# Down weights as 128 and 48 rows in two loads, and the sums of seven batches on GpSimd inside the tile loop

**Trace summary.** One profiled execution on the slowest core, in us unless ns is written; L12 is line 12 of the kernel. 1 busy time (PEld: TensorE's weight loads), 2 busy tenths in 40 slices (PEclk: granted clock), 3 DMA queues, 4 the chain that ended last, 5 costly groups with the idle time before them and its releaser, 6 DMA issues.

```text
span 796.0 us, 9721 instructions
## 1 busy us (share of the span) xinstructions
PE 516.2 (65%) x2410; PEld 303.6 (38%) x2410; DVE 412.1 (52%) x1240; ACT 159.3 (20%) x364; POOL 178.5 (22%) x264
## 2 busy tenths in 40 slices
PE   0225193859574848476528959889888988888600
PEld 0111042425241414142213536556555655655300
DVE  7516152685868686858364513333333333333398
ACT  0000032323231323232311212222222222222100
POOL 0022000023141414050541500000034326042240
PEclk9999985655565666555557989999999999999955
DMA  3069613145455555450514549989999999999820
GB/s 95 28 146 389 189 37 61 36 89 216 80 215 91 202 104 205 85 211 2 212 53 158 185 171 284 281 278 278 291 324 324 304 307 336 321 302 307 302 79 26
DMA packets 70236, 151.28 MB, mean 190 GB/s; under 512 B 9777, under 2 KB 44594, under 8 KB 68922
## 3 DMA queue, kind: packets, MB, share of 16 engines
q1 hardware_dynamic: 53554, 99.06, 43.0%
q0 software_dynamic: 15504, 50.87, 16.8%
q10 hardware_dynamic: 1152, 1.05, 0.4%
HBM read 92.52 MB, written 58.23 MB: 189 GB/s over the span
## 4 chain that ended last, share of the span: by engine, by line
PE 35%; DVE 19%; DMA 18%; issue 14%; POOL 5%; SPq 4%; ACT 4%; DVEq 0%; POOLq 0%
PE ps L1060 11%; DMA XR<-tok_rows 11%; PE pt L1075 6%; DVE acc L859 4%; DVE mx L604 3%; PE pav L930 3%; POOL tok_rows L402 3%; ACT XT L478 3%; PE pt L916 3%; DMA YG<-mt 3%; PE pj L1053 2%; PE ps L896 2%; DMA parts_d<-parts 2%; PE pj L877 2%; DMA ffn_rows<-zeros 1%
## 5 line engine op out<-in xcount | busy, mean ns | idle before, releaser
L1060 PE MATMUL ps<-W,XT 128*128 128x352 f32 x356 | 129.8, 487 | 20.3 <-ACT XT L478 19.9
L604 DVE TENSOR_REDUCE mx<-ps 128x2 f32<-128x512 f32 x128 | 85.5, 687 | 84.8 <-PE ps L896 81.9
L453 ACT ACTIVATE PT<-pt 128x512 f32<-128x512 f32 x128 | 74.8, 597 | 244.7 <-PE pt L916 243.8
L916 PE MATMUL pt<-YG 79*128 79x256 bf16 x256 | 69.5, 374 | 65.3 <-DMA YG<-mt 63.0
L824 DVE TENSOR_TENSOR INT<-SIL,ps 128x176 f32<-128x176 f32 x89 | 30.1, 338 | 155.9 <-ACT SIL L483 155.9
L896 PE MATMUL ps<-YG 76*128 76x256 bf16 x256 | 69.4, 370 | 35.3 <-DVE mx L604 35.2
L1075 PE MATMUL pt<-W,INTT 88*128 88x256 f32 x352 | 90.5, 378 | 0.0
L1060 PEld LDWEIGHTS ps<-W,XT 128*128 128x128 f32 x356 | 60.8, 190 | 60.7 <-ACT XT L478 38.9
L1075 PEld LDWEIGHTS pt<-W,INTT 88*128 88x128 f32 x352 | 66.7, 189 | 23.5
L402 POOL DMA_INDIRECT tok_rows<-h,idx x64 | 62.8, 981 | 19.4 <-issue 16.8
L421 POOL DMA_INDIRECT YG<-ffn_rows,idxall x64 | 61.6, 962 | 19.3 <-issue 17.1
(11 more groups left out here) (162 smaller groups left out, 577.8 us busy)
## 6 DMA issues: line engine op xcount, KB each, us to landing
W<-wexp_dram SPq DMA_DIRECT2D x92, 608.0 KB, 5.2
tok_rows<-zeros POOLq DMA_DIRECT2D x33, 512.0 KB, 7.5
ffn_rows<-zeros POOLq DMA_DIRECT2D x32, 512.0 KB, 4.8
XR<-tok_rows SPq DMA_DIRECT2D x92, 128.0 KB, 5.0
ffn_rows<-YR SPq DMA_DIRECT2D x88, 128.0 KB, 4.8
YG<-parts_d SPq DMA_DIRECT2D x72, 64.0 KB
YG<-parts_d SPq DMA_DIRECT2D x24, 192.0 KB
parts_d<-parts SPq DMA_DIRECT2D x8, 384.0 KB, 2.6
```

Of the source, the lines that this page charges most:

```text
L453: nc.scalar.activation(PT[:, hp % QUAD, s, :, :], pt[:, n % 2, :].rearrange("p (h t) -> p h t", h=2), ACT.Exp).then_inc(S["probs_ready"], 1)
L604: v.tensor_reduce(mx[:, tt, 2 * u:2 * u + 2], ps[:, n % 2, :].rearrange("p (h s) -> p h s", h=2), AX.X, ALU.max).then_inc(S["s_used"], 1)
L916: last = mm(pt[:, n % 2, a * T:(a + 1) * T], Kst[:, b % AHEAD, head, s * P:(s + 1) * P], Qst[:, b % AHEAD, head, :], start=True, stop=True)
L1060: last = mm(ps[:, n % 2, 0:2 * I], XT[:, n % 2, k, :], W[:, n % NBUF, k * 2 * I:(k + 1) * 2 * I], start=(k == 0), stop=(k == KF - 1))
```

**Timings so far.**

| | before |
|---|---|
| median of three runs | 796.63 us |
| profiled execution, its own time | 797.89 us |
| its span in the profile | 796.0 us |
| TensorE matmul busy | 516.2 us (65%) |
| VectorE busy | 412.1 us (52%) |
| ScalarE busy | 159.3 us (20%) |
| GpSimd busy | 178.5 us (22%) |
| chain that ended last | PE 35%, DVE 19%, DMA 18%, issue 14% |
| HBM read, written | 92.52 MB, 58.23 MB |
| weight load of a tile | 608.0 KB, 5.2 us from issue to landing |

**Computes.**

```python
I, E, TOP_K = 176, 64, 8               # hidden width of an expert, experts, experts per token
# x: (8, 128, 256); xf: its 1024 tokens after layernorm, 256 wide
topk_idx, topk_w = route(xf)           # 8 experts and weights per token
for Wg, Wu, Wd, w in experts:          # w is zero where a token didn't choose the expert
    g, u = xf @ Wg.T, xf @ Wu.T
    y = y + (silu(g) * u) @ Wd.T * w[:, None]      # Wd.T: 176 x 256
x = x + tanh(g_ffn[0]) * (y + shared_out)
```

**Patch.** The down weights of an expert are stored as their first 128 rows beside the gate and up weights, and the other 48 in a tensor of their own, so that a tile's weights are two loads: 128 x 960 and 48 x 256 values in place of 128 x 1,216. The transposes and the down matmuls are split in the same way. For batches 0 to 6 GpSimd multiplies the gathered rows by their weights in one operation and adds them pairwise; it does so for batch b - 1 after it has issued the gathers of batch b, and issues the store itself. VectorE sums batch 7 alone, each row on the semaphore of its own gather. The diff, without the declarations of semaphores and tiles:

```diff
@@ build: sizes
-IH = I // 2
+IR = I - P
+ADDS = 7
-WN = KF * 2 * I + 2 * T
+WG = KF * 2 * I
+WN = WG + T
+NP = WN + T
...
-        W = sb("W", [P, NBUF, WN])
+        W = sb("W", [P, NBUF, NP])
...
-        INTT = sb("INTT", [IH, 2, 2, P])
+        INTT = sb("INTT", [P, 2, 2, P])
+        accp = sb("accp", [P, T])
@@ SyncE
+            def load_expert(e, n):
+                sp.dma_start(W[:, n, 0:WN], wexp[bass.ds(e, 1), :, :].rearrange("a p n -> (a p) n")).then_inc(w_in[n], 16)
+                sp.dma_start(W[0:IR, n, WN:NP], wtail[bass.ds(e, 1), :, :].rearrange("a p n -> (a p) n")).then_inc(w_in[n], 16)
+
...
-                    sp.dma_start(W[:, n, :], wexp[bass.ds(e, 1), :, :].rearrange("a p n -> (a p) n")).then_inc(w_in[n], 16)
+                    load_expert(e, n)
@@ GpSimd
+            def combine(b):
+
+                if b == 0:
+                    pool.wait_ge(S["weights_kept"], 1)
+                    pool.wait_ge(S["ysh_ready"], B)
+                pool.wait_ge(yg_in[b], 16 * TOP)
+                rows = YG[:, b, :, :]
+                chain = Order(pool, S["added"])
+                chain.n = ADDS * b
+                chain.step(nc.gpsimd.tensor_tensor(rows, rows, wall[:, b, :].unsqueeze(2).broadcast_to([P, TOP, T]), ALU.mult))
+                for n in (4, 2, 1):
+                    chain.step(nc.gpsimd.tensor_tensor(rows[:, 0:n, :], rows[:, 0:n, :], rows[:, n:2 * n, :], ALU.add))
+                chain.step(nc.gpsimd.tensor_tensor(accp[:, :], rows[:, 0, :], ysh[:, b, :], ALU.add))
+                chain.step(nc.gpsimd.tensor_scalar(accp[:, :], accp[:, :], tg[:, 1:2], None, ALU.mult))
+                if b >= 2:
+                    pool.wait_ge(res_out[b % 2], 16 * (b // 2))
+                chain.step(nc.gpsimd.tensor_tensor(res[:, b % 2, :], accp[:, :], x1all[:, b, :], ALU.add))
+                pool.dma_start(out[b, :, :], res[:, b % 2, :]).then_inc(res_out[b % 2], 16)
+
...
-                                            bass.IndirectOffsetOnAxis(idxall[:, b, k:k + 1], 0)).then_inc(yg_in[b], 16)
+                                            bass.IndirectOffsetOnAxis(idxall[:, b, k:k + 1], 0)).then_inc(yg_last[k] if b == B - 1 else yg_in[b], 16)
+                if b:
+                    combine(b - 1)
@@ ScalarE
-            for b in range(B):
-                act.wait_ge(S["res_ready"], b + 1)
-                act.dma_start(out[b, :, :], res[:, b % 2, :]).then_inc(res_out[b % 2], 16)
+            act.wait_ge(S["res_ready"], 1)
+            act.dma_start(out[B - 1, :, :], acc[:, :]).then_inc(S["last_out"], 16)
+            act.wait_ge(S["last_out"], 16)
             for n in range(2):
-                act.wait_ge(res_out[n], 16 * (B // 2))
+                act.wait_ge(res_out[n], 16 * ((B - n) // 2))
@@ VectorE
-                v.tensor_copy(INTT[:, n % 2, :, :], pav[0:IH, 0:2 * P].rearrange("p (k c) -> p k c", k=2)).then_inc(S["it_copied"], 1)
+                v.tensor_copy(INTT[:, n % 2, :, :], pav[:, 0:2 * P].rearrange("p (k c) -> p k c", k=2)).then_inc(S["it_copied"], 1)
...
-            for b in range(B):
-                dve.wait_ge(yg_in[b], 16 * TOP)
-                if b:
-                    dve.wait_ge(S["res_ready"], b)
-                for k in range(TOP):
-                    step(v.scalar_tensor_tensor(acc[:, :], YG[:, b, k, :], wall[:, b, k:k + 1], acc[:, :] if k else ysh[:, b, :],
-                                                ALU.mult, ALU.add))
-                if b >= 2:
-                    dve.wait_ge(res_out[b % 2], 16 * (b // 2))
-                v.scalar_tensor_tensor(res[:, b % 2, :], acc[:, :], tg[:, 1:2], x1all[:, b, :], ALU.mult, ALU.add).then_inc(S["res_ready"], 1)
+            for k in range(TOP):
+                dve.wait_ge(yg_last[k], 16)
+                step(v.scalar_tensor_tensor(acc[:, :], YG[:, B - 1, k, :], wall[:, B - 1, k:k + 1], acc[:, :] if k else ysh[:, B - 1, :],
+                                            ALU.mult, ALU.add))
+            v.scalar_tensor_tensor(acc[:, :], acc[:, :], tg[:, 1:2], x1all[:, B - 1, :], ALU.mult, ALU.add).then_inc(S["res_ready"], 1)
@@ TensorE
-                for k in range(2):
-                    last = tr(pav[0:IH, k * P:(k + 1) * P], INT[:, n % 2, k * IH:(k + 1) * IH], ident)
+                tr(pav[:, 0:P], INT[:, n % 2, 0:P], ident)
+                last = tr(pav[0:IR, P:2 * P], INT[:, n % 2, P:I], ident)
...
-                for k in range(2):
-                    last = mm(pt[:, n % 2, 0:T], INTT[:, n % 2, k, :], W[0:IH, n, KF * 2 * I + k * T:KF * 2 * I + (k + 1) * T], start=(k == 0), stop=(k == 1))
+                mm(pt[:, n % 2, 0:T], INTT[:, n % 2, 0, :], W[:, n, WG:WN], start=True, stop=False)
+                last = mm(pt[:, n % 2, 0:T], INTT[0:IR, n % 2, 1, :], W[0:IR, n, WN:NP], start=False, stop=True)
```

More of the change, by code:

```diff
@@ L70, in restart, with build @@
         self.n = 0
-def build(nc, x, ctx_in, mask, gx, gf, cst, wsm, bv, eb, wexp, wshared, out):
+def build(nc, x, ctx_in, mask, gx, gf, cst, wsm, bv, eb, wexp, wtail, wshared, out):
     f32, bf16, u32, i32 = mybir.dt.float32, mybir.dt.bfloat16, mybir.dt.uint32, mybir.dt.int32
@@ L241, in build @@
             results_filled stored_ready pool_paused res_ready
-            shw_in sh_ready sh_silu sh_int sh_y ysh_ready """.split()
+            weights_kept added last_out shw_in sh_ready sh_silu sh_int sh_y ysh_ready """.split()
         S = {n: sem(n) for n in names}
@@ L247, in build @@
         yg_in = [sem(f"yg_in{n}") for n in range(B)]
+        yg_last = [sem(f"yg_last{k}") for k in range(TOP)]
         res_out = [sem(f"res_out{n}") for n in range(2)]
@@ L818, in _ @@
             keep_weights(B - 1)
+            v.tensor_copy(junk[:, 0:1], wall[:, B - 1, TOP - 1:TOP]).then_inc(S["weights_kept"], 1)
             dve.wait_ge(S["etab_ready"], 1)
@@ L1081, in tiles @@
                     inner_t(i, n)
-                    gate_up(i + 1, n + 1, 16 * (r + 1 + (n + 1) // NBUF))
+                    gate_up(i + 1, n + 1, 32 * (r + 1 + (n + 1) // NBUF))
                     down(i, n, r is 0 and n < 2)
@@ L1090, in _ @@
             rows_t(1, 1, 16)
-            gate_up(0, 0, 16)
+            gate_up(0, 0, 32)
             tiles(0)
@@ L1126 @@
     wgu = np.concatenate([gate, up], 1).transpose(0, 2, 1).reshape(E, KF, P, 2 * I).transpose(0, 2, 1, 3)
-    wd = dn.transpose(0, 2, 1).reshape(E, 2, IH, T).transpose(0, 2, 1, 3)
-    wexp = np.zeros((E, P, WN), np.float32)
-    wexp[:, :, 0:KF * 2 * I] = wgu.reshape(E, P, KF * 2 * I)
-    wexp[:, 0:IH, KF * 2 * I:] = wd.reshape(E, IH, 2 * T)
+    wd = dn.transpose(0, 2, 1)
+    wexp = np.concatenate([wgu.reshape(E, P, WG), wd[:, 0:P]], 2)
     shw = np.zeros((P, SN), np.float32)
@@ L1139 @@
         "cst": cst, "wsm": ws, "bv": a["L0_xattn_bv"].reshape(1, C), "eb": a["L0_ffn_e_bias"].reshape(1, E),
-        "wexp": wexp, "wshared": shw,
+        "wexp": wexp, "wtail": wd[:, P:I], "wshared": shw,
     }
```

**Outcome.** The edit cost 0.63% of the run time.

The changed kernel takes 805.44 us (median of 20 runs, 800.91 to 809.24); the kernel before, run beside it, 800.11 us (20 runs, 795.85 to 810.26). The ratio is 1.0063, with a 95% interval of 1.0037 to 1.0089: slower by 0.6%, where 774 us, about 3% faster, had been forecast. The profiled execution took 802.49 us, with a span of 800.7 us.

What follows compares the result with a forecast made beforehand. The prediction took TensorE waiting on row loads to bound the loop and GpSimd, not VectorE, to end the kernel. From 796.6 us it took 15.7 behind the loop and 7 in it, giving 774 us, range 765 to 784.

Steps and rivals of the forecast that it cites:

- 7 us in the tile loop: Tile loop: fewer weight bytes shorten the row-load waits of about 18 us, less a 0.34 us second issue; 7 us saved.
- 15.7 us behind it: Behind the loop: seven sums leave VectorE's tail and GpSimd ends the kernel at 780.3 us; 15.7 us saved.
- TensorE's matmul columns, and so its own time, stay.: Tile loop: TensorE's matmul work and time were taken as unchanged, with undisturbed tiles 3.01 us apart before.
- some 18 us of waits for rows: Tile loop: 88 tiles at 3.22 us each against 3.01 undisturbed, so about 18 us are waits for the row load.
- The relief of the DMA queues: Tile loop: weights fall from 608 to 528 KB a tile, demand from about 320 to 293 GB/s, removing part of the waits.
- The stated way to the other side: Tile loop: second issue delays each row load, 88 x 0.34, 30 us, ending at 811 us; given little, slower overall 0.04.
- Its sum of batch 6: Tail: after the last gather's issue by 766.84 us, GpSimd's seven operations, 8.6 us, and seven 0.3 us handoffs make 10.7.
- Behind the sum 2.7 us: Tail: an issue of some 0.5 us and 2.2 us, as followed the last VectorE result, taking 777.5 to 780.3 us.

**Why the prediction was wrong.**

The forecast was 774 us by two gains, 7 us in the tile loop and 15.7 us behind it. The measured kernel is 0.6% slower: in the profiled executions the loop lost 16.6 us and the tail gained 9.3.

**The step that failed: "TensorE's matmul columns, and so its own time, stay."** The columns did stay, the time did not, and nothing was put down for it. The main cause of the outcome is that the 176 rows of the down matmul were cut as 128 and 48: twice in each tile TensorE goes between matmuls on more than 64 rows and matmuls on 64 or fewer, and each time the next weight load waits 0.33 us where it had run under the matmuls before. Between 470 and 745 us that is 27.2 us in 82 waits and 24.9 us in 75, where the kernel before has none. Undisturbed tiles went from 3.01 to 3.35 us apart; 88 times 0.34 is 29.9 us, against some 18 us of waits for rows that could have been won at all; most of those went (19.3 us to 3.0 between 470 and 745 us), tiles further apart leave a row load more time, and the loop lost 16.6 us. One size shows the cause: with the second matmul on 72 rows, everything else as in the changed kernel, these waits vanish, a tile is again 3.01 us behind the one before where nothing else holds it, and the kernel takes 792.75 us (ratio to before 0.9898); on 64 rows they are back, with tiles 3.35 us apart and 799.73 us in one run. The kernel before had a change of row count too, 88 to 128, and paid nothing for it. The Trainium skill, TensorEngine Tiling (Array Packing), Key Properties, says that changing the tiling mode drains TensorE, and its Tiling Modes list row tiles of 128, 64 and 32; the measured step between 64 and 72 rows agrees. That a matmul's row count alone changes such a mode is inferred from this step; the runs show the waits and where they begin.

**The relief of the DMA queues was real.** A tile's weights fell from 608 to 528 KB, and between 600 and 750 us the queues went from a busy share of 0.96 to 0.87. Part of that is only the slower tiles: with 72 rows and the second load issued by ScalarE, where the tiles are fast again, it is 0.92. There the loop takes 278.1 us instead of 283.6: 5.5 us less, one profiled execution against another, near the 7 us forecast, and the transposes' weight loads wait 12.0 us for rows instead of 19.3. The ratios agree, if narrowly: 0.9767 (0.9722 to 0.9813) against 0.9883 (0.9797 to 0.9968) with GpSimd's sums alone. In the changed kernel itself it does not show.

**The stated way to the other side, a second issue on SyncE that delays every tile's row load, was given little chance and is not what made the kernel slower.** In the changed kernel the row load is 2.2% of the chain that ended last, from 440 us on. It was priced at 0.34 us a tile, the issue's own duration; that TensorE lost 0.34 us a tile as well is a coincidence. But the issue has a cost that shows once TensorE is fast again: it takes 0.52 us of the queue, and what matters is the queue's total. A round of four tiles then takes SyncE at least 12.64 us and 12.95 on average, more than TensorE's 12.04 (four times 3.01). In the changed kernel that is hidden, since TensorE needs 13.40 us (four times 3.35) by the waits above, and SyncE still waited 13.0 us for TensorE between 480 and 740 us (48.0 before the change). With the 72 rows it waited 2.8 us only, and the loop gave back 9.2 us only. With the second issue moved to ScalarE it gave 12.9 us more, and the ratio was 0.9767. So the loop's +16.6 us are, undone in this order, 9.2 for the row counts, 12.9 for the second issue and -5.5 for what is left, the fewer bytes above all; in another order the first two would be divided otherwise, as either hides the other.

**Behind the loop the mechanism was right and one term was mis-sized.** GpSimd ends the kernel, as forecast. Its sum of batch 6 was put at 10.7 us and took 11.1, which is luck in part: the seven operations were put at 8.6 us and took 10.6, and the seven handoffs were put at 0.3 us each, 2.1 in all, where the gaps between the operations were about 0.1 us; the time from the end of the loop to its start was put at 17.0 and took 16.5. Behind the sum 2.7 us were counted, an issue and a landing, as they stood behind VectorE's last result; it was 9.2 us. GpSimd has a closing of its own, about 8 us behind its last work, which in the kernel before lay hidden under VectorE's sums (over at 774.2 us of 796.0). These 6.5 us are the miss, 15.7 forecast against 9.3 measured; the other two terms cancel within 0.1. It does not hang on GpSimd's last store: with that store issued by ScalarE the closing still ended 8.1 us behind the last sum and the ratio was 1.0049. With batch 6 summed by VectorE, while GpSimd issues the last gathers, the tail fell from 36.8 to 24.1 us and the ratio to 0.9916; the kernel still ends with the closing, at 790.7 of 791.0 us.

**That GpSimd's sums would not disturb the tiles** was assumed without a word, and held: with the sums alone and the weights as before, the loop takes 283.7 us against 283.6, and the kernel 790.13 us, ratio 0.9883. That is also what the half of the change that helped is worth by itself.

**What to carry to other kernels.**

Cut a contraction so that consecutive matmuls stay on the same side of the step, which lies above 64 rows and not above 72; 88 and 88, or 128 and a padded 72, cost nothing here where 128 and 48 cost 0.34 us for each pass (float32, granted clock 1.00). Price a new DMA issue by the issuing queue's whole round against the round of the engine that it feeds, since a queue with little slack is a limit in waiting. Before the last work is given to an engine that used to finish early, look at what that engine does behind its last work, and leave it something that is over well before the end.

**What the runs showed of the hardware.**

- GpSimd's elementwise cost on float32: 3.61 us for a multiply of 2,048 elements a partition with a broadcast second input, 2.36, 1.27 and 0.73 us for adds of 1,024, 512 and 256 (two SBUF inputs; means over seven batches), and 0.93 us for 256 elements times a scalar.
- VectorE was held up by GpSimd where both read SBUF twice. The last three sums of VectorE fell beside GpSimd's first four operations and took 8.37 us together, where one takes 0.48 us alone; the first of them took 4.49 us, up to 0.3 us behind the end of GpSimd's multiply. The Trainium skill, SBUF — State Buffer, Who interferes with whom, says that a VectorE operation with two SBUF inputs contends with a GpSimd operation that reads SBUF, and that the port pair they share is an exclusive lock; the trace agrees. Inside the loop VectorE's operations have at most one SBUF input, and there its times did not move (a result copy took 425 ns before and after). In the tail it cost little, as GpSimd was the later one and lost only some 0.06 us in each add beside VectorE's work (2.41 us for 1,024 elements, where the mean in the loop was 2.35).
- GpSimd's closing ended 7.4 to 8.1 us behind its last instruction in the kernels looked at, whether that was a gather, a store or an addition.
